# Core C's queries and keys split into bf16 parts by VectorE and ScalarE in three steps, instead of by GpSimd and VectorE side by side

## The chip, the cores and the metric

The kernel runs on the 8 cores of one Trainium2 chip, the same program on each with its own share of the batch: of 32 sequences, each core computes 4. The metric is the device time in microseconds of the slowest of the eight cores. The engines are TensorE (PE; its weight loads are shown as PEld), VectorE (DVE), ScalarE (ACT), GpSimd (POOL) and SyncE (SP), which here only issues DMAs.

## The reference, cut to what matters

The input is x of 32 x 256 x 128, fp32. Two transformer blocks follow, each with its own modulation of a LayerNorm. The parts are called A (8-head attention), B (two layers of windowed attention with rotary positions and a gated feed-forward), C (16-head attention with rotary positions, 8 numbers a head) and D (a feed-forward with weights and activations quantised to fp4). What the change touches is C:

```python
q, k, v = h @ W_q.T, h @ W_k.T, h @ W_v.T    # 16 heads of 8
q, k = rope(q), rope(k)
p = softmax(q @ k.T / sqrt(8))
x = x + ga * ((p @ v) @ W_o.T)
```

## The kernel before

**Lanes.** A core's four sequences are four lanes, written a, b, c, d (indices 0 to 3); a fifth list, s, holds the setup. Each lane has its own buffers and two PSUM banks. `lane_steps` (L200) gives a lane's list of steps from A to D, the same for every engine; an engine's branch for a step holds that engine's share of it, and many steps are empty on some engines.

**Order.** Each engine works through its instructions in order. In which order the lanes' steps stand on it is written out in `TURNS`, one string for each of the five queues: "b2 a" means two steps of lane b, then one of lane a. `in_turns` (L214) unrolls it. The strings take no part in the computation: a different string is another order of the same steps, and semaphores keep each step behind what it needs. An engine that comes to a step whose input isn't there stands until it is.

**Core C.** `C.qk`: TensorE makes the queries and, with rows swapped, their partners, and the same for keys, each a bank of 128x512. VectorE multiplies them by the rotary tables (L1447). `C.split`: the sum of the two halves is the query (or key) itself, in fp32; it is split into three bf16 parts whose sum is the number: hi is the number rounded to bf16, mid the rest rounded, lo the rest of that. The rounding is a copy into a bf16 tile. For the keys VectorE does all five instructions one after another (L1455 to L1463); for the queries GpSimd does the same five at the same time (L741 to L749), its rounding written as a multiplication by one.

`C.stack` on SP (L640 to L664): six DMAs write the parts of a lane to bounce buffers in HBM as they become ready (`C_PARTS`, L45: the count of the split's semaphore to wait for, 0 for queries or 1 for keys, and the part). Then, for each of two groups of eight heads, one DMA loads the queries' parts and three load the keys' parts into stacks of 72 rows, so that one matmul of 72 rows adds up all nine products of parts. The query's load stands first. The load of a side waits until its three writes have landed. SP issues DMAs in order, and other lanes' DMAs stand between them.

The attention itself (`c_steps`, L73): a "max" step makes the scores of a head (TensorE L783), and VectorE takes their negated maximum (L1223); "neg" splits these maxima into three parts (L1233 to L1239), "rows" turns them into rows that SP copies into the stack (L675), "weights" makes the scores again transposed with the maximum taken off (L803) and ScalarE takes their exponential (L1118), "values" multiplies by v (L820). The last step of part B before it in other lanes, which stands around it on the engines: `gate` and `up` (TensorE L901, ScalarE's Gelu L1182 behind a table load L1082, VectorE's product L1424), `down` (TensorE L1006), `out` (TensorE L989).

In the code below, `wait_ge(*is_filled(L, name))` waits for TensorE to have filled a bank and `is_taken` for it to have been read.

Of the kernel before, what the change touches and what calls it, by code (L numbers as in the profile page):

```python
# [44 lines left out]
C_PARTS = [(2, 0, 0), (2, 1, 0), (4, 0, 1), (5, 0, 2), (4, 1, 1), (5, 1, 2)]  # L45
# [131 lines left out]
def geglu_phases(l):  # L177
# [8 lines left out]
            + [("C.qk",), ("C.v",), ("C.split",)] + [("C.stack", n) for n in range(len(C_PARTS) + 2 * CGROUPS)])  # L186
# [27 lines left out]
def in_turns(turns, steps):  # L214

    at = [0] * len(steps)
    for n, runs in enumerate(turns.split()):
# [20 lines left out]
    ),  # L238
    "gpsimd": (
# [13 lines left out]
    ),  # L253
    "tensor": (
# [14 lines left out]
    ),  # L269
    "scalar": (  # L270
# [13 lines left out]
    ),  # L284
    "vector": (
# [24 lines left out]
def build(nc, ctx, a, out, n_batch):  # L310
# [23 lines left out]
    w1 = sb("w1", [P, DEPTH, 2 * HID])  # L334
    w2 = sb("w2", [P, DEPTH, 3, P])
    xpos = sb("xpos", [P, DEPTH, NT, 4, DH])
    one_col = sb("one_col", [P, 1])
    wg_q = sb("wg_q", [P, FF])
    wu_q = sb("wu_q", [P, FF])
    wd_q = sb("wd_q", [P, 3, P])  # L340
# [1274 lines left out]
```

## Time and profile before

| | |
|---|---|
| median of 3 runs | 437.85 us (437.31 to 463.75) |
| the profiled execution | 438.2 us |
| its slowest core, core 1: span | 436.4 us |
| spans of the eight cores | 430.9 to 436.4 us |
| busy on core 1: PE / DVE / ACT / POOL | 379.0 / 335.0 / 291.5 / 163.5 us |
| chain that ended last, by engine | PE 42%, DVE 26%, ACT 18%, DMA 5% |

The span goes from the first to the last instruction of a core; the execution's time is 1.8 us longer. The median is the time that the text goes by. Busy shares are means over the whole run, in which one part of the network follows another.

### The profile page before, as it was taken

Reading aid. Unit: us, or ns where it says so; the run is one execution under the profiler, and the core shown is the slowest. Engines: PE = TensorE matmul, PEld = TensorE weight load, DVE = VectorE, ACT = ScalarE, POOL = GpSimd, SP = SyncE. Lnnn points to the kernel's source line nnn. Section 1 sums busy time; section 2 is a strip of 40 time slices with the busy share of each in tenths; the row PEclk is TensorE's granted clock in tenths of the full one; section 3 lists DMA queues with packets and bytes.
Section 4 is the critical chain, followed back from the end, with each engine's and each line's share of the span. In section 5 each row is a group of like instructions: output and inputs, shape, how many; then the busy total and the mean of one; then the engine's idle time right before and its main releaser. Section 6 shows DMA issues by size and latency. Waiting matters only on the chain.

```text
span 436.4 us, 7879 instructions; the slowest of 8 cores (430.9 to 436.4 us)
## 1 busy us (share of the span) xinstructions
PE 379.0 (87%) x2433; PEld 247.0 (57%) x2433; DVE 335.0 (77%) x1135; ACT 291.5 (67%) x787; POOL 163.5 (37%) x220
## 2 busy tenths in 40 slices
PE   2889899899999989999989879978868999988666
PEld 2656667546645656567745656755634555545344
DVE  3697544698699647888699557779999579887994
ACT  1116989777998998979886998843332548885122
POOL 5001346378559625576167445624033000000000
PEclk9998999999999999999999999999978579999679
DMA  6990000000000000000000002242315500000001
GB/s 160 249 268 19 2 0 3 0 3 0 2 1 2 2 0 2 0 2 2 0 2 0 2 2 89 54 94 65 88 31 141 121 3 5 1 3 2 1 0 48
DMA packets 15452, 15.99 MB, mean 37 GB/s; under 512 B 2110, under 2 KB 13096, under 8 KB 15400
## 3 DMA queue, kind: packets, MB, share of 16 engines
q1 hardware_dynamic: 15412, 15.50, 13.6%
q8 instruction: 20, 0.33, 0.3%
q14 instruction: 20, 0.16, 0.1%
HBM read 13.30 MB, written 2.10 MB: 35 GB/s over the span
## 4 chain that ended last, share of the span: by engine, by line
PE 42%; DVE 26%; ACT 18%; DMA 5%; issue 4%; POOL 2%; SPq 1%; DVEq 0%; POOLq 0%; ACTq 0%
ACT back L1106 9%; PE banks L888 6%; PE banks L894 6%; PE banks L901 5%; PE banks L871 4%; DVE neg_c L1223 4%; PE banks L820 4%; PE banks L839 3%; PE banks L803 3%; ACT front L1118 3%; PE banks L783 3%; PE banks L989 3%; DMA front<-bounce_k 2%; DVE back L1257 2%; PE banks L857 2%
## 5 line engine op out<-in xcount | busy, mean ns | idle before, releaser
L763 POOL TENSOR_TENSOR back<-back,rz 128x256 f32<-128x256 f32 x96 | 70.6, 758 | 74.3 <-DVE rz L1272 74.1
L1118 ACT ACTIVATE front<-banks 128x512 f32<-128x512 f32 (+3 forms) x116 | 70.8, 642 | 34.5 <-PE banks L894 22.3
L1118 ACT ACTIVATE back<-banks 128x512 f32<-128x512 f32 (+1 forms) x120 | 57.1, 495 | 42.6 <-PE banks L803 21.7
L1257 DVE CUSTOM_DVE_ANT_0 back<-banks,masks 128x128 f32<-128x128 f32 x192 | 52.5, 331 | 21.4 <-PE banks L839 21.2
L717 POOL TENSOR_TENSOR rstd<-rstd,minus_half 128x2 f32<-128x2 f32 x24 | 16.8, 699 | 135.5 <-DVE rstd L1330 135.4
L1106 ACT ACTIVATE back<-back,bias,qk_rn 128x128 f32<-128x128 f32 (+1 forms) x128 | 64.9, 512 | 0.4 <-DVE bias L1266 0.3
L894 PE MATMUL banks<-wqkv_b,shifted 128*128 128x512 f32 x96 | 50.1, 616 | 2.5 <-DVEq L1397 1.6
L1223 DVE TENSOR_REDUCE neg_c<-banks 128x2 f32<-128x512 f32 x64 | 42.1, 685 | 11.7 <-PE banks L783 11.1
L723 POOL TENSOR_TENSOR back<-back 128x512 f32<-128x512 f32 x32 | 40.5, 1274 | 12.5 <-DVE back L1393 12.2
L839 PE MATMUL banks<-front 64*128 64x128 f32 (+2 forms) x384 | 40.4, 333 | 4.8 <-DVE negmax L1257 2.3
L871 PE MATMUL banks<-front 128*64 128x128 f32 (+2 forms) x384 | 37.1, 319 | 2.0 <-ACT front L1118 1.6
L839 PEld LDWEIGHTS banks<-front 64*128 64x128 f32 x384 | 26.5, 190 | 17.6 <-issue 14.1
L871 PEld LDWEIGHTS banks<-front 128*64 128x64 f32 x384 | 23.4, 136 | 22.9 <-ACT front L1118 10.7
L783 PE MATMUL banks<-front 72*128 72x256 bf16 x128 | 28.0, 321 | 7.5 <-DMA front<-bounce_k 3.7
L857 PE MATMUL banks<-ident,back 128*128 128x128 f32 x96 | 27.5, 287 | 4.5 <-POOL back L763 2.6
L901 PE MATMUL banks<-hT,early 128*128 128x256 f32 x96 | 27.6, 439 | 3.8 <-DVE front L1350 2.5
L803 PE MATMUL banks<-front 75*128 75x256 bf16 x128 | 27.4, 311 | 2.2 <-ACT back L1118 1.6
L1106 ACT ACTIVATE back<-back,negmax 128x128 f32<-128x128 f32 x64 | 28.2, 444 | 1.7 <-DVE negmax L1257 1.6
L888 PE MATMUL banks<-ident,normed 128*128 128x128 f32 x64 | 14.6, 321 | 14.1 <-DMA normed<-in_x 7.4
L859 PE MATMUL banks<-ident,back 128*128 128x128 f32 x96 | 26.2, 273 | 0.0
L858 PE MATMUL banks<-ident,back 128*128 128x128 f32 x96 | 26.2, 273 | 0.0
L901 PE MATMUL banks<-hT,w 128*128 128x256 f32 (+1 forms) x96 | 23.9, 387 | 2.0 <-ACT front L1182 1.0
(153 smaller groups left out, 781.5 us busy)
## 6 DMA issues: line engine op xcount, KB each, us to landing
front<-bounce_q SPq DMA_DIRECT2D x8, 288.0 KB
front<-bounce_k SPq DMA_DIRECT2D x24, 96.0 KB
wqkv_b<-in_wqkv_b SPq DMA_DIRECT2D x2, 768.0 KB
early<-in_wqkv_a SPq DMA_DIRECT2D x3, 256.0 KB, 6.6
bounce_q<-back SPq DMA_DIRECT2D x12, 64.0 KB, 1.8
bounce_k<-back SPq DMA_DIRECT2D x12, 64.0 KB
w<-in_w SPq DMA_DIRECT2D x2, 341.0 KB
normed<-in_x SPq DMA_DIRECT2D x4, 128.0 KB, 3.9
```

The source lines that it names most:

```text
L723: g.tensor_tensor(qk_cos[L][:, u, :], qk_cos[L][:, u, :], qk_sin[L][:, u % 2, :], ALU.add).then_inc(rotary_sum[L], 1)
L763: last = g.tensor_tensor(weights, weights, rz[L][:, two, t:t + 1].broadcast_to([P, 2, cols.stop - cols.start]), ALU.mult)
L783: last = mm(ps(L, name)[:, t * T:(t + 1) * T], q[0:C_DATA, h, t * P:(t + 1) * P], k[0:C_DATA, h, :], start=True, stop=True)
L839: last = mm(ps(L, f"S{p}.{a}")[:, cols_of(core, t)], qT[L][rows, c, t * P:(t + 1) * P], kT[L][rows, c, first_key(core, t):(t + 1) * P], st ...
L871: last = mm(acc[DH * a:DH * (a + 1), s * P:(reach, T)[s]], v_ab[L][:, s, 2 * c + a, :], probsT[L][:, a, s * reach:(reach, reach + P)[s]], ...
L888: last = tp(ps(L, name)[0:rows, col:col + P], src, ident[:])
L894: mm(ps(L, name)[:, 0:w.shape[-1]], src[:, t * P:(t + 1) * P], w, start=True, stop=True).then_inc(sem_filled(L, name), 1)
L901: last = mm(ps(L, name)[0:w.shape[-1], col:col + T], w, src, start=True, stop=True)
L1106: last = f(weights, weights, ACT.Exp, scale=scale, bias=shift[:, b, t:t + 1], accum_out=z[L][:, b, t:t + 1])
L1118: f(dst, src, func).then_inc(sem_taken(L, name), 1)
L1223: v.tensor_reduce(neg_c[L][:, C_ORDER[n], :], ps(L, name).rearrange("p (t n) -> p t n", t=NT), AX_X, ALU.max, negate=True).then_inc(sem_ta ...
L1257: last = v.tensor_tensor_reduce(pair_probs[L][:, b, mine], ps(L, name)[:, cols_of(core, t)], masks[:, 0 if core == "A" else 1, mine], -1.0 ...
```

## The change

The split becomes three steps, `C.split` 0, 1 and 2, in the lists of all engines. In step 0 VectorE makes the two sums (keys, then queries) and ScalarE rounds both to hi; in step 1 VectorE takes both rests and ScalarE rounds both to mid; in step 2 VectorE takes both lo. GpSimd has no part in it, and its column of ones goes. In the bounce writes and in the loads of the stacks the keys come ahead of the queries. All five strings of `TURNS` are new.

```diff
-C_PARTS = [(2, 0, 0), (2, 1, 0), (4, 0, 1), (5, 0, 2), (4, 1, 1), (5, 1, 2)]
+C_PARTS = [(2, 1, 0), (2, 0, 0), (4, 1, 1), (4, 0, 1), (5, 1, 2), (5, 0, 2)]
...
-            + [("C.qk",), ("C.v",), ("C.split",)] + [("C.stack", n) for n in range(len(C_PARTS) + 2 * CGROUPS)])
+            + [("C.qk",), ("C.v",), ("C.split", 0), ("C.split", 1), ("C.split", 2)] + [("C.stack", n) for n in range(len(C_PARTS) + 2 * CGROUPS)])
...
-                g, w = divmod(n - len(C_PARTS), 2)
+                g, w = (n - len(C_PARTS)) // 2, 1 - (n - len(C_PARTS)) % 2
...
-            elif phase == "C.split":
-
-                q, rest = qk_c[L][:, 0, 0, :], qk_c[L][:, 0, 1, :]
-                hi, mid, lo = (parts[L][:, 0, m, :] for m in range(3))
-                n, ones = 0, one_col[:].broadcast_to([P, T])
-
-                pool.wait_ge(*is_taken(L, "C.q"))
-                g.tensor_tensor(q, q, rest, ALU.add).then_inc(q_split_step[L], 1)
...
-                g.tensor_tensor(lo, rest, mid, ALU.subtract).then_inc(q_split_step[L], 1)
...
+            elif phase == "C.split":
+
+                k, = args
+                for w, step in ((1, k_split_step), (0, q_split_step)):
+                    if k < 2:
+                        act.wait_ge(step[L], 2 * k + 1)
+                        f(parts[L][:, w, k, :], qk_c[L][:, w, k, :], ACT.Copy).then_inc(step[L], 1)
...
-                k, rest = qk_c[L][:, 1, 0, :], qk_c[L][:, 1, 1, :]
-                hi, mid, lo = (parts[L][:, 1, m, :] for m in range(3))
...
+                k, = args
+                for w, step, name in ((1, k_split_step, "C.k"), (0, q_split_step, "C.q")):
+                    whole, rest = qk_c[L][:, w, 0, :], qk_c[L][:, w, 1, :]
+                    hi, mid, lo = (parts[L][:, w, m, :] for m in range(3))
+                    if k == 0:
+                        dve.wait_ge(*is_taken(L, name))
+                        v.tensor_tensor(whole, whole, rest, ALU.add).then_inc(step[L], 1)
+                    elif k == 1:
+                        dve.wait_ge(step[L], 2)
+                        v.tensor_tensor(rest, whole, hi, ALU.subtract).then_inc(step[L], 1)
+                    else:
+                        dve.wait_ge(step[L], 4)
+                        v.tensor_tensor(lo, rest, mid, ALU.subtract).then_inc(step[L], 1)
```

The strings, unrolled around lane c's split, the first lane to come to it (steps that are empty on the engine left out; pair steps are those of part B's attention):

```text
VectorE before: c:C.qk  c:C.split  b:pair.turn.3  a:up.1  d:pair.scores.3  d:pair.turn.2  a:down.1  a:x_of_B  a:stats.4
                c:max.0  d:pair.turn.3  c:max.1  a:normed.4  b:out.B1  c:max.2
VectorE after:  c:C.qk  b:pair.turn.3  c:C.split.0  c:C.split.1  c:C.split.2  a:up.1  d:pair.scores.3  d:pair.turn.2
                a:down.1  a:x_of_B  a:stats.4  b:out.B1  d:pair.turn.3  a:normed.4  c:max.0
ScalarE before: d:pair.turn.1  b:pair.turn.2  a:gate.1  d:pair.values.1  b:pair.values.2  c:C.v  b:pair.turn.3
                d:pair.scores.3  b:pair.values.3
ScalarE after:  c:C.v  d:pair.turn.1  b:pair.turn.2  a:gate.1  c:C.split.0  d:pair.values.1  c:C.split.1  b:pair.values.2
                b:pair.turn.3  b:pair.values.3  d:pair.scores.3
TensorE before: a:down.1  b:pair.values.3  d:pair.turn.2  a:tok.4  c:max.0  c:max.1  b:out.B1  c:max.2  d:pair.values.2  c:max.3
TensorE after:  a:down.1  b:pair.values.3  d:pair.turn.2  a:tok.4  b:out.B1  c:max.0  c:max.1  d:pair.values.2
VectorE, lane a, after: a:C.qk  b:normed.3  a:C.split.0  c:max.2  a:C.split.1  d:out.B1  c:max.3  a:C.split.2
VectorE, lane b, after: b:C.qk  b:C.split.0  b:C.split.1  c:max.11  b:C.split.2
VectorE, lane d, after: d:C.qk  a:max.8  d:C.split.0  b:max.0  b:max.1  d:C.split.1  d:C.split.2
SP before: lane c's 6 writes and 4 loads, lane a's 6 writes and 2 loads, c:rows.0, lane a's last 2 loads, ...
SP after:  lane c's 6 writes and 4 loads, lane a's 6 writes and 4 loads, c:rows.0, ...
```

## Rows read from the trace of the kernel before

**Rows 1.** Cores: span and mean granted TensorE clock

```profile
core 1: 436.4 us, clock 0.949
...
core 4: 430.9 us, clock 0.964
```

**Rows 2.** Busy time by stretch, core 1: us; PE, PEld, DVE, ACT, POOL busy; clock

```profile
275.00:290.00 15.00, 11.00 (x80) 8.15 (x80) 9.91 (x31) 10.30 (x26) 6.68 (x10) 1.00 0.48 102
290.00:305.00 15.00, 13.35 (x84) 9.85 (x82) 14.58 (x38) 5.72 (x12) 6.21 (x9) 1.00 0.17 51
305.00:320.00 15.00, 12.39 (x69) 9.02 (x70) 13.89 (x35) 5.50 (x11) 2.52 (x4) 1.00 0.23 66
320.00:335.00 15.00, 12.09 (x61) 5.97 (x59) 14.01 (x35) 3.98 (x12) 5.28 (x9) 0.66 0.36 101
335.00:350.00 15.00, 13.59 (x83) 7.81 (x84) 9.94 (x19) 6.98 (x13) 0.41 (x1) 0.61 0.49 112
```

**Rows 3.** The same view, core 4

```profile
335.00:350.00 15.00, 13.77 (x128) 7.32 (x125) 13.62 (x26) 10.14 (x22) 1.48 (x3) 1.00 0.45 118
```

**Rows 4.** Groups by line and shape, DVE: the key split

```profile
L1459 DVE TENSOR_TENSOR back<-back 128x256 f32<-128x256 f32 x4 | 2.9, 725 | 0.1
L1463 DVE TENSOR_TENSOR back<-back 128x256 bf16<-128x256 f32 x4 | 2.5, 635 | 0.1
L1455 DVE TENSOR_TENSOR back<-back 128x256 f32<-128x256 f32 x4 | 2.3, 567 | 0.1
L1457 DVE CAST back<-back 128x256 bf16<-128x256 f32 x4 | 2.1, 528 | 0.1
L1461 DVE CAST back<-back 128x256 bf16<-128x256 f32 x4 | 2.1, 528 | 0.1
```

**Rows 5.** Groups by line and shape, POOL: first and last line of the query split

```profile
L741 POOL TENSOR_TENSOR back<-back 128x256 f32<-128x256 f32 x4 | 2.9, 729 | 16.1 <-DVE back L1447 16.1
...
L749 POOL TENSOR_TENSOR back<-back 128x256 bf16<-128x256 f32 x4 | 2.7, 684 | 0.3
```

**Rows 6.** Timeline, DVE: start, us, line, operation, [idle <- releaser]

```profile
274.88 0.90 DVE L1455 TENSOR_TENSOR back<-back 128x256 f32<-128x256 f32 x1
...
277.94 0.84 DVE L1463 TENSOR_TENSOR back<-back 128x256 bf16<-128x256 f32 x1
...
280.37 1.27 DVE L1424 SCALAR_TENSOR_TENSOR front<-banks,columns,front 128x256 f32<-128x256 f32 x3 [1.49 <-PE banks L901]
...
289.27 0.69 DVE L1223 TENSOR_REDUCE neg_c<-banks 128x2 f32<-128x512 f32 x1 [2.08 <-PE banks L783]
...
309.34 0.69 DVE L1223 TENSOR_REDUCE neg_c<-banks 128x2 f32<-128x512 f32 x1 [0.70 <-PE banks L783]
...
323.24 0.29 DVE L1457 CAST back<-back 128x256 bf16<-128x256 f32 x1
323.57 0.43 DVE L1459 TENSOR_TENSOR back<-back 128x256 f32<-128x256 f32 x1
```

**Rows 7.** Timeline, ACT around lane c

```profile
277.01 1.28 ACT L1082 ACT_TABLE_LOAD   x1
278.31 1.19 ACT L1182 ACTIVATE front<-banks,columns 128x256 f32<-128x256 f32 x3
```

**Rows 8.** Groups by line and shape, ACT: takes of 128x256

```profile
L1118 ACT ACTIVATE back<-banks 128x256 f32<-128x256 f32 x56 | 20.9, 379 | 20.5 <-PE banks L871 14.3 <-PE banks L888 5.6
```

**Rows 9.** Timeline, SP queue: first key loads of lane c

```profile
281.97 1.24 SPq L663 DMA_DIRECT2D front<-bounce_k  x3
```

**Rows 10.** Chain that ended last, in order of time: start, us, what

```profile
282.79 6.00 DMA front<-bounce_k
...
304.06 4.80 DMA front<-bounce_k
```

**Rows 11.** Timeline, PE

```profile
288.84 0.61 PE L783 MATMUL banks<-front 72*128 72x256 bf16 x4 [2.67 <-DMA front<-bounce_k]
289.28 1.89 PE L989 MATMUL banks<-back,wo_b 128*128 128x256 f32 x8
```

More of the change, by code:

```diff
@@ L336, in build @@
     xpos = sb("xpos", [P, DEPTH, NT, 4, DH])
-    one_col = sb("one_col", [P, 1])
     wg_q = sb("wg_q", [P, FF])
@@ L691, in _ @@
         g.memset(ss_bias[:], 0.5 * math.log(SS_SCALE))
-        g.memset(one_col[:], 1.0)
         for L in range(LANES):
@@ L733, in phase_step @@
                                 ALU.mult).then_inc(keys_scaled[L], 1)
-            elif phase == "C.split":
-                q, rest = qk_c[L][:, 0, 0, :], qk_c[L][:, 0, 1, :]
-                hi, mid, lo = (parts[L][:, 0, m, :] for m in range(3))
-                n, ones = 0, one_col[:].broadcast_to([P, T])
-                pool.wait_ge(*is_taken(L, "C.q"))
-                g.tensor_tensor(q, q, rest, ALU.add).then_inc(q_split_step[L], 1)
-                pool.wait_ge(q_split_step[L], n + 1)
-                g.tensor_tensor(hi, q, ones, ALU.mult).then_inc(q_split_step[L], 1)
-                pool.wait_ge(q_split_step[L], n + 2)
-                g.tensor_tensor(rest, q, hi, ALU.subtract).then_inc(q_split_step[L], 1)
-                pool.wait_ge(q_split_step[L], n + 3)
-                g.tensor_tensor(mid, rest, ones, ALU.mult).then_inc(q_split_step[L], 1)
-                pool.wait_ge(q_split_step[L], n + 4)
-                g.tensor_tensor(lo, rest, mid, ALU.subtract).then_inc(q_split_step[L], 1)
         def core_step(L, core, part, n):
@@ L1449, in phase_step @@
             elif phase == "C.split":
-                k, rest = qk_c[L][:, 1, 0, :], qk_c[L][:, 1, 1, :]
-                hi, mid, lo = (parts[L][:, 1, m, :] for m in range(3))
-                n = 0
-                dve.wait_ge(*is_taken(L, "C.k"))
-                v.tensor_tensor(k, k, rest, ALU.add).then_inc(k_split_step[L], 1)
-                dve.wait_ge(k_split_step[L], n + 1)
-                v.tensor_copy(hi, k).then_inc(k_split_step[L], 1)
-                dve.wait_ge(k_split_step[L], n + 2)
-                v.tensor_tensor(rest, k, hi, ALU.subtract).then_inc(k_split_step[L], 1)
-                dve.wait_ge(k_split_step[L], n + 3)
-                v.tensor_copy(mid, rest).then_inc(k_split_step[L], 1)
-                dve.wait_ge(k_split_step[L], n + 4)
-                v.tensor_tensor(lo, rest, mid, ALU.subtract).then_inc(k_split_step[L], 1)
+                k, = args
[11 more added lines that the diff above has]
+                        v.tensor_tensor(lo, rest, mid, ALU.subtract).then_inc(step[L], 1)
             elif phase == "C.tok":
```

120 rows, old and new, of the table TURNS are left out of this document.

## The prediction

> **What bounds the kernel now.** I read the list of cores first. The slowest, core 1, spans 436.4 us at a mean granted clock of 0.949; core 4 needs 430.9 us at 0.964 [rows 1]. The program is the same on both, so the reader sees that 5.5 us hang on the clock that TensorE is granted, and that a change here is judged by the core that fares worst.
>
> Next I read the busy time by stretch [rows 2], since one mean over the run would hide that its limit changes. From 275 to 290 us no engine is full: TensorE works 11.00 of 15 us, VectorE 9.91, ScalarE 10.30. From 290 to 335 VectorE is the bound: 14.58, 13.89 and 14.01 of 15 us, 94% of the time, while ScalarE works some 5 of 15. After that TensorE is, at a clock of 0.66 and then 0.61, near its lower level of 1.2 GHz where 1.00 is 2.4. Core 4 has 1.00 in the stretch 335 to 350 and does 128 matmul records there instead of 83 [rows 3]. So three things price an edit of core C's split: VectorE's time between 290 and 335 us, any standing of VectorE or TensorE before that, and the clock.
>
> Then the chain that ended last and the timelines: in this stage the chain goes from lane c's split over its bounce buffers into the loads of the stacks, whose last pieces are 6.00 us in lane c and 4.80 us in lane a [rows 10]. TensorE stands 2.67 us for lane c's stack at 288.84 [rows 11], VectorE 2.08 us for the scores that follow [rows 6].
>
> **What is removed and added.** GpSimd loses 20 instructions, five a lane, of 0.68 to 0.73 us [rows 5], some 3.5 us a lane. They ran beside VectorE's key split, so their time is not on the path. What they did cost is VectorE's speed: with GpSimd beside it, lane c's add took 0.90 and its last subtraction 0.84 us; in lane b, where GpSimd had finished, a subtraction took 0.43 and a rounding 0.29 us [rows 6].
>
> VectorE had 20 instructions in five groups of 2.3, 2.1, 2.9, 2.1 and 2.5 us, together 11.9 us [rows 4]. It now has six a lane, adds and subtractions for keys and queries, with nobody beside them: 24 x 0.43 = 10.3 us. That is 1.6 us less. Lane c's share is 3.80 us (from 274.88 to 278.78 with the gaps left out) against 6 x 0.43 = 2.58, so 1.2 of the 1.6 fall where VectorE waits anyway [rows 2, 6]. I count 0.4 us.
>
> ScalarE gets 16 roundings. The trace has no SBUF copy of that shape on it; the nearest row is its take of 128x256 from a bank, 0.38 us [rows 8]. A bound below is the 0.29 of VectorE's rounding [rows 6], a bound above the 0.73 of GpSimd's add of that shape [rows 5]; with four of them in a lane's chain, the ends are 0.4 us less and 1.4 us more in lane c. I take 0.38: 6.1 us in all. From 290 to 335 us ScalarE is idle two thirds of the time and that hides them; without that cover they would cost the 6.1.
>
> **Lane c: the split in three steps has a hole.** VectorE's step 0 (two adds) starts at 274.88 as before and ends at 275.74. Its step 1 needs the first roundings, and ScalarE's list has lane a's Gelus ahead of them: a table load from 277.01 to 278.29 and three Gelus up to 279.50 [rows 7]. Two short takes of lane c's values are also moved ahead of these; I put them at 0.45 together, between nothing and two times 0.38. So the roundings begin at 279.95. From here: keys' hi until 280.33, queries' until 280.71; VectorE's two subtractions until 281.2; on ScalarE a take of lane d (0.38), then keys' mid until 281.5 and queries' until 281.85; VectorE's last two subtractions until 282.3. A hand-over within VectorE is 0.04 us (323.53 to 323.57) [rows 6], and I take no more from engine to engine; the bound above is the 0.43 from TensorE's start at 288.84 to VectorE's at 289.27, which holds a matmul too [rows 6, 11], and would add 1.6 us over four hand-overs. Before, lo was there at 278.78 [rows 6]. That is 3.5 us later.
>
> Behind VectorE's waiting instruction stand lane a's up product (before at 280.37, where VectorE had itself stood 1.49 us for TensorE) and lane d's scores; it moves by 2.0 us and not by 3.5, as part of the new standing replaces the old.
>
> The DMA part: before, 10.0 us passed from lo (278.78) to the first scores (288.84) [rows 6, 11]. The key loads are now issued ahead of the query load. Their three issues take 1.24 us [rows 9] and run while the queries' bounce lands, but the one query load then ends the row; the bytes are the same. I take 0.3 us off, between nothing and the 1.2 us by which lane a's last piece is shorter than lane c's [rows 10]. Lane c's stack is thus 3.2 us later, at 292.0. SP's list is otherwise harmless: lane c's first negated rows now stand behind lane a's four loads, which are issued before those rows exist.
>
> What covers it: TensorE's new list puts lane b's output product, 1.89 us [rows 11], ahead of lane c's first scores instead of behind them, and ScalarE's list feeds it earlier. The net loss is 3.2 - 1.9 = 1.3 us. VectorE has two short steps pulled forward in the same way, and I give it the same 1.3.
>
> **Lanes a, b, d.** Here the three steps lie between other steps of VectorE, and ScalarE is mostly free. Lane a's split is spread around two score maxima and two residual adds, so its lo comes some 2.6 us later than before, and the standing of 0.70 us before its first maximum at 309.34 [rows 6] grows. The lag there lies between 1.3 (nothing added) and 2.6; I take 2.0. Lane b's split is listed earlier than before, right behind its products, and lane d's is tied to lane b's stack; by the lists the two cancel.
>
> **Sum.** From 310 to 335 us VectorE is the bound, so the lag stays: 2.0 - 0.4 = 1.6 us. The profiled execution took 438.2 us (436.4 of span and 1.8 around it); that gives 439.8. It lies 0.35 above the median of 437.85, so the forecast is 439.4 us. A measurement of this kernel can tell about 2% from no change, below 429.1 or above 446.6.
>
> All five order lists are written anew. I compared them step by step: of the steps that TensorE, VectorE and ScalarE carry out in both, 98% move by at most five places, with a mean of 1.0 to 1.3. So I price the rest of the order at nothing, and give it 2.5 us to either side, the size of one standing such as the 2.67 us before lane c's scores [rows 11].
>
> The Trainium skill speaks against moving the roundings. "ScalarE: Activation LUTs", section Rules for kernel authors, has simple elementwise work belong on VectorE, which it calls up to about three times faster per element. The trace agrees in direction, 0.29 against 0.38 us [rows 6, 8]. By that rule the roundings left on VectorE would be 16 x 0.29 = 4.6 us of its time, more than the 1.6 us gained, but would spare lane c its 3.5 us. The same section budgets about 2.7 us for a switch of table set; the row shows 1.28 [rows 7], and the measurement decides. With 2.7 lane c's roundings would come 1.4 us later and the sum would be 440.8, an estimate from that page.
>
> **Rivals.**
> 1. *The hole is paid whole.* The roundings wait behind the Gelus and nothing pulled forward helps, since TensorE's and VectorE's lists have one entry point after it. Then 3.5 us stay, less 0.4: 438.2 + 3.1 - 0.35 = 441.0. For it: VectorE has no slack from 290 on [rows 2]. Against it: the 1.89 us product is ready work. The skill's rule of the paragraph above would lead here too.
> 2. *The hole is covered.* ScalarE is free sooner, or the stack's transfer sets the time anyway; only VectorE's gain of 1.6 stays: 436.2. For it: both engines stood 2 to 2.7 us there before [rows 6, 11]. Against it: ScalarE's table load is on record.
> 3. *Faster by the clock.* The lower clock between 335 and 350 us is gone on every core, as on core 4 [rows 2, 3]: 439.4 - 5.5 = 433.9. For it: one core shows it, and a shorter VectorE part feeds TensorE more evenly. Against it: all eight cores must get it, and nothing in the change brings TensorE new work.
> 4. *Slower by over 2%.* The standing before lane c's scores comes at 290 us, TensorE's clock falls there instead of at 320, and the stretches 290 to 320 get the 0.66 and 0.61 of 320 to 350 [rows 2]. TensorE's 13.35 + 12.39 = 25.7 us of work then take 25.7 / 0.635 = 40.5 us, 10.5 more than the 30: 439.4 + 10.5 = 449.9. It decides if the granted clock of 290 to 305 us is no longer 1.00. Against it: the 2.67 us of standing before left it at 1.00 [rows 2, 11].
> 5. *The change is not what moves the time.* The new lists are, somewhere else in the run: 437 to 442 on most draws, at the ends 433 and 446.
>
> **Chances and range.** Forecast (438 to 441) 0.40; rival 1, 0.15; rival 2, 0.15; rival 3, 0.13; rival 4, 0.07; rival 5, 0.10. The range 433.0 to 446.0 takes in all but rival 4 and the tails of 3 and 5. Faster by over 2% needs rival 3 together with a lucky order: 0.04. Slower by over 2% is rival 4 and the upper tail of rival 1 with a worse clock: 0.09. Within 2%: 0.87.
>
> **What would show it.** Right: adds and subtractions of 128x256 on VectorE near 0.43 us in all four lanes; 16 roundings of some 0.38 us on ScalarE; VectorE standing some 4 us at lane c's step 1, released by ScalarE behind the Gelus; lane c's first scores near 292 us behind lane b's output product; VectorE still above 90% from 295 to 335. Wrong: subtractions that stay at 0.8 us (then GpSimd was not the reason), roundings far from 0.38, lane c's stack no later than 289 us, or a lag at 310 us that is gone by 335. If the clock by stretch differs on the slowest core, the forecast misses by that, not by the split.

## The result, and the profile after

The changed kernel takes 443.57 us (median), the kernel before in the same measurement 437.72: a ratio of 1.0133, 95% interval 1.0108 to 1.0159. That is 5.8 us more, where the forecast of 439.4 said 1.6: inside the range of 433.0 to 446.0, above the 438 to 441 of the forecast itself, and within 2%. All ratios in this text leave out executions in which the cores of one die ran at a lowered clock. The profiled execution took 443.8 us. Its cores:

```profile
core 0: 434.5 us, clock 0.961
...
core 5: 442.0 us, clock 0.942
```

Core 5 is the slowest, 5.6 us beyond core 1 of before [rows 1]. Its busy time by stretch, in the columns of [rows 2]:

```profile
275.00:290.00 15.00, 10.65 (x72) 7.47 (x70) 9.79 (x33) 10.62 (x25) 4.86 (x7) 1.00 0.27 72
290.00:305.00 15.00, 12.52 (x68) 9.52 (x68) 9.39 (x27) 6.06 (x14) 1.05 (x3) 0.77 0.21 52
305.00:320.00 15.00, 10.99 (x47) 7.68 (x48) 11.49 (x30) 4.10 (x9) 1.31 (x2) 0.79 0.41 93
320.00:335.00 15.00, 10.85 (x57) 6.97 (x56) 14.11 (x32) 5.95 (x14) 0.69 (x1) 0.84 0.16 44
335.00:350.00 15.00, 14.06 (x106) 7.76 (x105) 13.47 (x34) 7.46 (x18) 0.00 (x0) 0.84 0.45 111
```

Set beside [rows 2], VectorE has lost its full stretches: 9.39 and 11.49 us from 290 to 320, where it had 14.58 and 13.89. TensorE's clock there is 0.77 and 0.79 instead of 1.00, and it completes 68 + 47 records instead of 84 + 69. From 320 to 350 the clock is 0.84 where it was 0.66 and 0.61, so part comes back. The loss is made between 275 and 320 us.

The split itself, by groups (line, shapes, count | busy us, mean ns | idle time of the engine before them):

```profile
L1440 DVE TENSOR_TENSOR back<-back 128x256 f32<-128x256 f32 x8 | 3.4, 467 | 0.0
L1443 DVE TENSOR_TENSOR back<-back 128x256 f32<-128x256 f32 x8 | 3.0, 418 | 3.3 <-ACT back L1167 3.3
L1446 DVE TENSOR_TENSOR back<-back 128x256 bf16<-128x256 f32 x8 | 3.0, 420 | 0.3
...
L1167 ACT ACTIVATE back<-back 128x256 bf16<-128x256 f32 x16 | 5.8, 414 | 0.0
```

The prices hold: 0.42 us for a subtraction with no GpSimd beside it, 9.4 us for VectorE's 24, 5.8 us for ScalarE's sixteen roundings, which overlap a little (a mean of 0.41, 0.36 each back to back). What VectorE stands for them, 3.3 us, is nearly all one hole in lane c. Its two sides, VectorE first and then ScalarE (start, us):

```profile
274.87 1.15 DVE L1440 TENSOR_TENSOR back<-back 128x256 f32<-128x256 f32 x2
279.08 0.76 DVE L1443 TENSOR_TENSOR back<-back 128x256 f32<-128x256 f32 x2 [3.07 <-ACT back L1167]
279.99 0.76 DVE L1446 TENSOR_TENSOR back<-back 128x256 bf16<-128x256 f32 x2
...
276.26 1.28 ACT L1058 ACT_TABLE_LOAD   x1
277.55 1.19 ACT L1158 ACTIVATE front<-banks,columns 128x256 f32<-128x256 f32 x3
278.64 0.71 ACT L1167 ACTIVATE back<-back 128x256 bf16<-128x256 f32 x2
279.54 0.75 ACT L1167 ACTIVATE back<-back 128x256 bf16<-128x256 f32 x2
```

VectorE has its sums at 276.0 and stands 3.07 us while ScalarE loads lane a's Gelu table and does the Gelus; lo ends at 280.75 where it ended at 278.78 [rows 6]. Then the loads and the scores (SP's queue and TensorE, by the timeline):

```profile
284.25 1.23 SPq L656 DMA_DIRECT2D front<-bounce_k  x3
285.58 0.84 SPq L651 DMA_DIRECT2D front<-bounce_q  x1
...
285.79 1.89 PE L965 MATMUL banks<-back,wo_b 128*128 128x256 f32 x8
291.62 1.03 PE L759 MATMUL banks<-front 72*128 72x256 bf16 x4 [3.93 <-DMA front<-bounce_q]
...
314.22 1.04 PE L759 MATMUL banks<-front 72*128 72x256 bf16 x4 [2.99 <-DMA front<-bounce_q]
```

and the longest pieces there of the chain that ended last:

```profile
285.58 5.99 DMA front<-bounce_q
...
307.95 6.22 DMA front<-bounce_q
```

Lane b's output product does run ahead of the scores, at 285.79, and TensorE still stands 3.93 us behind it, 1.26 more than before [rows 11]. The fair point to compare is the one where the product and the first two heads' scores are all done: 291.17 before [rows 11], 292.65 now, 1.5 us later. The last piece in the chain is now a query load of 6 us, where it was a key load [rows 10]. In lane a TensorE stands 2.99 us; before, it stood 1.03 there:

```profile
308.91 0.39 PE L783 MATMUL banks<-front 72*128 72x256 bf16 x2 [1.03 <-DMA front<-bounce_k]
```

The lag of the slowest cores is 2.8 us at lane c's first scores, 5.3 at lane a's and 5.6 at the end.

A single slowest core is a matter of luck, so from here on I also use the middle of the eight cores (the median of what the timeline of each core gives): first scores of lane c at 286.6 before and 291.0 after, lane a's lo at 299.7 and 303.0, lane a's first score maximum at 308.8 and 313.3, span 434.1 and 439.7. The point where product and two heads' scores are done is 290.8 before and 291.9 after, 1.2 us later.

### The profile page after: what moved, and what is told of

It is laid out like the page before. It is cut to its first block, busy times and chain, and to the rows that moved or that the text cites. A ratio compares the mean times of both kernels' runs of the same rounds, so it can differ in the third digit from the quotient of the medians.

```text
span 442.0 us, 7878 instructions; the slowest of 8 cores (434.5 to 442.0 us)
## 1 busy us (share of the span) xinstructions
PE 382.1 (86%) x2433; PEld 249.9 (57%) x2433; DVE 332.2 (75%) x1139; ACT 295.9 (67%) x803; POOL 149.6 (34%) x199
## 4 chain that ended last, share of the span: by engine, by line
PE 50%; DVE 22%; ACT 18%; DMA 5%; issue 3%; SPq 1%; POOL 0%; DVEq 0%; ACTq 0%
PE banks L864 7%; ACT back L1082 6%; PE banks L870 6%; PE banks L877 5%; PE banks L815 5%; PE banks L847 5%; PE banks L965 4%; PE banks L796 3%; PE banks L759 3%; ACT back L1094 3%; DMA front<-bounce_q 3%; DVE back L1240 3%; PE banks L779 3%; ACT L1058 2%; DVE neg_c L1206 2%
## 5 line engine op out<-in xcount | busy, mean ns | idle before, releaser
L847 PE MATMUL banks<-front 128*64 128x128 f32 (+2 forms) x384 | 38.3, 324 | 3.0 <-ACT front L1094 2.9
L759 PE MATMUL banks<-front 72*128 72x256 bf16 x128 | 27.0, 325 | 10.8 <-DMA front<-bounce_q 6.9
L779 PE MATMUL banks<-front 75*128 75x256 bf16 x128 | 25.7, 299 | 3.0 <-ACT back L1094 2.4
L877 PE MATMUL banks<-hT,w 128*128 128x256 f32 (+1 forms) x96 | 25.1, 402 | 3.1 <-ACT front L1158 3.1
```

The source lines that it names most:

```text
L759: last = mm(ps(L, name)[:, t * T:(t + 1) * T], q[0:C_DATA, h, t * P:(t + 1) * P], k[0:C_DATA, h, :], start=True, stop=True)
L847: last = mm(acc[DH * a:DH * (a + 1), s * P:(reach, T)[s]], v_ab[L][:, s, 2 * c + a, :], probsT[L][:, a, s * reach:(reach, reach + P)[s]], ...
L877: last = mm(ps(L, name)[0:w.shape[-1], col:col + T], w, src, start=True, stop=True)
```

## The experiments

Two theories stood at the start. Theory 1: lanes c's and a's stacks come late, through the hand-over to ScalarE and through the order of the loads. Theory 2: the new lists cost the time somewhere else. A third came from the clocks above. The column "lo c" is the end of lane c's split, "scores c" its first scores and "lo a" lane a's end, all for the middle core, in us.

| kernel | ratio to before, 95% | lo c | scores c | lo a |
|---|---|---|---|---|
| before | 1 | 277.3 | 286.6 | 299.7 |
| after | 1.0133 (1.0108 to 1.0159) | 280.5 | 291.0 | 303.0 |
| e5: new split, old lists and DMA order | 1.0254 (1.0214 to 1.0294) | 282.0 | 292.3 | 307.0 |
| e11: e5 with the roundings on VectorE | 1.0038 (1.0010 to 1.0067) | 276.7 | 286.7 | 299.0 |
| e3: after, roundings on VectorE | 1.0097 (1.0059 to 1.0136) | 278.5 | 289.6 | 302.0 |
| e7: e3 with the old DMA order | 1.0060 (1.0029 to 1.0091) | 278.7 | 287.6 | 299.0 |
| e12: after with the old DMA order | 1.0120 (1.0068 to 1.0173) | 280.6 | 290.9 | 303.0 |
| e6: before with the new DMA order | 1.0096 (1.0063 to 1.0129) | 277.2 | 287.1 | 299.9 |
| e2: after, lane c's roundings earlier | 1.0104 (1.0054 to 1.0155) | 277.7 | 289.4 | 300.5 |
| e8: after, TensorE kept busy | 1.0076 (1.0045 to 1.0107) | 280.5 | 290.7 | 300.9 |
| e9: e7, lane d's split together | 1.0100 (1.0058 to 1.0142) | 278.3 | 287.7 | 299.0 |
| e10: e9, TensorE kept busy | 1.0078 (1.0044 to 1.0112) | 277.6 | 287.5 | 298.5 |

### The hand-over to ScalarE: e5 and e11

e5 has the new split, its three steps in a loop at the place of the old one, and the lists and the DMA order of before; only ScalarE's entries for lanes b and d moved a few places up. In the list of steps, against the changed kernel:

```diff
-("C.split", 0), ("C.split", 1), ("C.split", 2)
+("C.split",)
```

> The new split in the old order lists with the old DMA order: VectorE's three steps stand together, ScalarE's roundings stand where the old lists had the empty split step (in lanes b and d one or two steps earlier, ahead of exponentials). Theory 1: VectorE stands in lane c behind the Gelus for 4 us or more, and the time is 440 us or above (440 to 445). Theory 2: 438 us.

It cost 2.5%, more than the full change. VectorE's idle time at the rests in the whole run (groups):

```profile
L1436 DVE TENSOR_TENSOR back<-back 128x256 f32<-128x256 f32 x8 | 3.0, 422 | 11.3 <-ACT back L1160 11.2
```

and lane c's part of it (timeline):

```profile
280.46 0.76 DVE L1436 TENSOR_TENSOR back<-back 128x256 f32<-128x256 f32 x2 [5.07 <-ACT back L1160]
```

11.2 us of standing, against 3.3 with the new lists. The kernel with the same split and DMA order in the new lists (e12) is at 1.0120, so the new lists hold the waits down. e11 takes ScalarE out, with the lists of before untouched; the roundings stand on VectorE, right behind its step of the same number:

```diff
-f(parts[L][:, w, k, :], qk_c[L][:, w, k, :], ACT.Copy)
+v.tensor_copy(parts[L][:, w, k, :], qk_c[L][:, w, k, :])
```

> The kernel before with its own lists and DMA order and the whole split on VectorE, its sixteen roundings too (40 instructions of 128x256 in a lane's three steps together, none on GpSimd or ScalarE). Lane c's lo part should end near 279 us as before (the split took 3.8 us so in the other lists, and 3.9 before). Theory 1 (stack times, DMA order and clock make the loss): 436.5 to 439.5, as before. Rival (VectorE's extra work in the lanes' stages is paid whole, half of 40 instructions at 0.3 to 0.4 us against what it did before): 441 or more.

1.0038: of e5's 2.5%, the hand-over to ScalarE is 2.2. The rival of e11's expectation falls. Lane c's split on core 1 of e11:

```profile
273.57 0.76 DVE L1442 TENSOR_TENSOR back<-back 128x256 f32<-128x256 f32 x2
274.25 0.49 DVE L1452 CAST back<-back 128x256 bf16<-128x256 f32 x2
274.65 0.75 DVE L1445 TENSOR_TENSOR back<-back 128x256 f32<-128x256 f32 x2
275.33 0.49 DVE L1452 CAST back<-back 128x256 bf16<-128x256 f32 x2
275.73 0.75 DVE L1448 TENSOR_TENSOR back<-back 128x256 bf16<-128x256 f32 x2
```

Ten instructions, keys and queries, in 2.91 us. Before, VectorE's five for the keys alone took 3.90 us beside GpSimd [rows 6].

### The same in the new lists: e3 and e2

e3 makes the same edit in the changed kernel.

> The changed kernel with all 16 roundings on VectorE, behind its adds and subtractions in the same steps, nothing of the split on ScalarE. Theory 1: lane c's lo is there 2.4 us earlier (some 278.3 us instead of 280.75), since nothing waits behind the Gelus; VectorE gets 16 x 0.29 = 4.6 us of work but stood 8 us more between 290 and 320 us; the time falls to 441 us (440 to 442). Theory 2: 443.6. Rival (VectorE is the bound and the roundings are paid whole): 446 to 448.

The ratio falls from 1.0133 to 1.0097, some 60% of what theory 1 wanted; the intervals overlap. The queue of SP and TensorE on its slowest core:

```profile
283.42 0.84 SPq L651 DMA_DIRECT2D front<-bounce_q  x1
...
291.26 1.03 PE L759 MATMUL banks<-front 72*128 72x256 bf16 x4 [3.58 <-DMA front<-bounce_q]
```

Between the slowest cores, the query load is issued 2.16 us sooner than after the change (285.58), and the scores come 0.36 us sooner. On the middle cores the load is issued 2.1 us sooner and the scores come 1.4 us sooner. So part of what is won ahead of the loads is lost in them, and most of it on the slowest core.

e2 keeps ScalarE and puts lane c's roundings ahead of lane a's Gelus:

```diff
 # TURNS["scalar"], unrolled
+c:C.split.0  c:C.split.1  a:gate.1
-a:gate.1  c:C.split.0 ... c:C.split.1
```

> The changed kernel with ScalarE's first two steps of lane c's split moved ahead of lane a's Gelus. Theory 1a (the hole behind the Gelus is what lane c loses): lane c's lo part ends near 279.2 us instead of 280.75, its first scores come some 1.5 us sooner (290.1) and the time falls to 441 or less. Theory 1b (the loads of the row share the queue, and the query load of the first half lands with the last of them; the run with the roundings on VectorE had lo at 279.3 and first scores at 291.3): the first scores move by under 0.5 us and the time stays at 442.5 to 444. Theory 2 (the lists elsewhere): 443 to 444.

Lane c's lo came 2.8 us sooner and the time 0.3%: neither 1a's 441 (it took 442.1) nor 1b's standing loads. ScalarE and TensorE on its slowest core:

```profile
278.73 1.19 ACT L1146 ACTIVATE front<-banks,columns 128x256 f32<-128x256 f32 x3
...
279.62 2.93 PE L865 MATMUL banks<-hT,w 128*128 128x256 f32 x6 [2.66 <-ACT front L1146]
...
289.29 1.89 PE L953 MATMUL banks<-back,wo_b 128*128 128x256 f32 x8
291.02 0.60 PE L747 MATMUL banks<-front 72*128 72x256 bf16 x4
```

The hole has moved. The Gelus are 1.2 us later, so TensorE stands 2.66 us for a bank that they read; its next six records take 2.93 us, at a mean granted clock of 0.77 in the stretch 275 to 290. Lane b's output product comes at 289.29 instead of 285.79, and the scores, listed behind it, now wait for TensorE's order and no longer for a load.

### The order of the DMAs: e6, e7, e12, e1

e6 is the kernel before with two lines changed (the new ones):

```diff
+C_PARTS = [(2, 1, 0), (2, 0, 0), (4, 1, 1), (4, 0, 1), (5, 1, 2), (5, 0, 2)]
+g, w = (n - len(C_PARTS)) // 2, 1 - (n - len(C_PARTS)) % 2
```

> The kernel before with the DMA order alone changed (keys ahead of queries in the writes and in the loads). If the order costs what the traces differ in (0.8 us of lane c, 1.3 us of lane a): 438.5 to 440.5, first scores of lane c on the slowest core near 289.6, released by the query load. If the order is worth nothing or the 0.3 us gain of the prediction: 437 to 438.

1.0096: some 4 us, more than expected, and no gain. Core 6, its slowest, waits for the query load, as expected, though sooner than I had put it:

```profile
287.35 1.04 PE L783 MATMUL banks<-front 72*128 72x256 bf16 x4 [2.52 <-DMA front<-bounce_q]
```

The middle core's first scores are only 0.5 us late, and from lo to them it takes 9.2 us as before, so the trace finds a small part of the 4. e7 and e12 undo the order (queries first) in e3 and in the changed kernel.

> The changed kernel with the sixteen roundings on VectorE and the DMA order of before (queries ahead of keys). Theory 1 (both the hole and the order of the loads delay lane c): lo ends near 279.2, first scores near 289.5 on the slowest core and near 288 on the median one, the granted clock between 290 and 305 us is 1.00 on most cores, and the time is 436 to 440. Theory 2 (the lists cost it elsewhere): 442 to 444 whatever lane c does.

> The changed kernel with the DMA order of before alone, taken once more. Theory 1 by what the other runs showed of the order (0.4% to 1%): 440 to 442. If the order is worth nothing here: 443 to 444.

e7 is 0.4% under e3 (the intervals overlap). Its lane c is 1.0 us late at the scores, its lane a level with before, and its clock from 290 to 305 us is 1.00 on all eight cores; that agrees with theory 1 (the time, 440.9, is between the two forecasts). e12 is 0.1% under after, which is nothing, and its scores come as late (290.9): with ScalarE's roundings in the chain, no effect of the order was found, while with VectorE's the middle cores went from 10.9 us between lo and scores (e3) to 9.3 (e7). e1 was e12's kernel in an earlier measurement.

> The changed kernel with the old DMA order: queries ahead of keys in the bounce writes and in the stack loads. Theory 1 (the stacks of lanes c and a come late, by the split in three steps and by the query load that now ends the row): from lo to the first scores 10.0 us in lane c and 9.0 in lane a, as in the kernel before, instead of 10.9 and 10.3; the time 441.5 us (440.5 to 442.5) instead of 443.6. Theory 2 (the new order lists cost the time, somewhere else): 443.6, no change.

Its times lay between 447 and 468 us, too far apart for a ratio. Its trace has 9.7 us from lane c's lo to the first scores on the middle cores, e12's has 10.5, for one and the same kernel.

### The clock: e8 and e10

e8 gives TensorE products of constants where it stands, into the bank that the scores then overwrite: three in lane c, two in lane a. TensorE's wait for that bank now comes ahead of its wait for the stack. They came out at 0.49 us each, half of what I had reckoned.

```diff
+wait_free(pe, L, name)
+for _ in range({2: 3, 0: 2}.get(L, 0) if n == 0 else 0):
+    mm(ps(L, name)[:, 0:T], wo_b[:, 1, 0, :], wqkv_b[:, 1, 0:T], start=True, stop=True)
 if n % CGROUP == 0:
-    g = n // CGROUP
-    pe.wait_ge(stack_loaded[g][L], 16 * STACK_DMAS[g])
-wait_free(pe, L, name)
+    pe.wait_ge(stack_loaded[n // CGROUP][L], 16 * STACK_DMAS[n // CGROUP])
```

> The changed kernel with three products of constants (about 0.95 us each, into the bank that the scores then overwrite) ahead of lane c's first scores and two ahead of lane a's, where TensorE stands and waits for the loads. The scores come no sooner. Clock theory (the fall of the granted clock between 290 and 320 us, which follows the standing, carries a good part of the loss): clock 0.9 to 1.00 there and a time of 437 to 441. Standing theory (the late data alone): clock as it will, time 443 to 444.5.

Lane c's scores came no sooner (290.7 for 291.0), and the time fell by 0.6%, to an interval just clear of that of the changed kernel. The windows of two of e8's cores (header: core and columns; clock third from the end):

```profile
core 0: us, PE busy (x) PEld busy (x) DVE busy (x) ACT busy (x) POOL busy (x), PEclk, DMA share, GB/s
290.00:305.00 15.00, 12.80 (x82) 9.64 (x83) 12.90 (x35) 7.28 (x16) 1.75 (x3) 1.00 0.24 63
305.00:320.00 15.00, 12.33 (x67) 8.81 (x66) 14.07 (x34) 4.41 (x9) 0.69 (x1) 1.00 0.28 73
...
core 1: us, PE busy (x) PEld busy (x) DVE busy (x) ACT busy (x) POOL busy (x), PEclk, DMA share, GB/s
290.00:305.00 15.00, 12.78 (x68) 9.81 (x68) 8.72 (x23) 5.34 (x12) 0.69 (x1) 0.77 0.21 43
```

Six of its eight cores have 1.00 from 290 to 305 us; in the changed kernel none had more than 0.89. Core 0 does 82 records there, core 1, at 0.77, 68. VectorE's wait for TensorE behind lane c's first maximum shows what that is worth; core 5 after the change, then core 0 of e8 (e8's core 1, at 0.77, still waits 2.05):

```profile
295.00 0.49 DVE L1306 BATCH_NORM_STATS2 stats<-banks 128x6 f32<-128x128 f32 x2 [2.05 <-PE banks L864]
...
292.25 0.49 DVE L1307 BATCH_NORM_STATS2 stats<-banks 128x6 f32<-128x128 f32 x2 [0.81 <-PE banks L865]
```

With the clock up, lane a's lo ends at 300.9 instead of 303.0, and its first maximum comes at 310.3 instead of 313.3. Nothing but TensorE's idle time was touched: the fall of the clock behind the standing costs the changed kernel about 2.5 us (0.7 to 4.3 by the two intervals).

That is not simply a share of the 5.8 us, for the kernel before has such a fall too. Core 1, its slowest, on which the prediction rests, kept 1.00 behind lane c's stand [rows 2]; the other seven cores had 0.50 to 0.84 from 288 to 292 us. Core 4, which stood 2.47 us:

```profile
core 4: us, PE busy (x) PEld busy (x) DVE busy (x) ACT busy (x) POOL busy (x), PEclk, DMA share, GB/s
288.00:292.00 4.00, 4.00 (x12) 2.65 (x13) 2.13 (x7) 0.00 (x0) 1.40 (x2) 0.50 0.05 11
```

After the change all eight cores have it, and later: 0.77 to 0.89 from 290 to 305 us, where the eight had 0.85 to 1.00 before. A second fall is new: from 305 to 320 us all eight had 1.00 before, and seven have 0.78 to 0.89 after. What the constants would give the kernel before was not run.

### The lists: e4, e9, e10

e4 is the old split and DMA order in the new lists.

> The new order lists with the old split (GpSimd for the queries, VectorE for the keys, all of it in step 0) and the old DMA order. Theory 1: lane c's and lane a's stacks are as early as before, and the time is that of before, 438 us (436.5 to 439.5). Theory 2: 443 us, the lists carry the loss.

1.0372 (1.0322 to 1.0422) says little of the lists. The new string of GpSimd was written with nothing to do in the split, and lane a's split stood behind other steps there:

```profile
318.22 1.03 PE L777 MATMUL banks<-front 72*128 72x256 bf16 x4 [7.12 <-DMA front<-bounce_k]
```

The better comparison is e7 with e11, which differ in the lists alone: 1.0060 and 1.0038, intervals overlapping. In all kernels with the new lists lane d's lo is late (338.6 us in e7, 334.9 before, middle cores). e9 puts its steps together on VectorE's list, right behind `d:C.v`.

> The kernel with the roundings on VectorE and queries ahead of keys in the DMAs, and lane d's three steps of the split put together on VectorE's list, right behind its product's sums. In that kernel lanes c and a were level with the kernel before, and lane d's lo part ended 3.6 us later (337.9 against 334.3, middle of the cores). If lane d's lateness carries what is left of the loss (0.6%): lo near 335.5, time within 0.3% of before (437 to 439.5). If it is covered by the rest of the lanes' stages: no change, 440 to 441.5.

Lane d's lo came at 336.5 and the time did not fall, so that was not the cost. e10 adds the constants (one and two) to e9:

> As the run with lane d's split together, and one product of constants ahead of lane c's first scores and two ahead of lane a's, where TensorE stands for 1 and 2 us. Clock theory: granted clock 1.00 between 290 and 320 us on most cores, and 1 to 2 us under that run, 435 to 438.5, which would be level with the kernel before or below it. Standing theory: the same time as that run.

1.0078 against 1.0100, inside both intervals: no verdict, and not below before. No kernel of this study beat the kernel before.

## Where the prediction was right and where it missed, point by point

The direction was right, and the time lies in the range; but that is owed to the width of the range, as the sum of 1.6 us stands against 5.8. The step that failed is the lag in lane a.

- **VectorE's saving** was right in kind: 24 instructions, 9.4 us for the 10.3 forecast. So was ScalarE's price, 5.8 us for 6.1. "I count 0.4 us" of gain was never seen in the time, since VectorE was not full from 290 to 320 any more; its forecast of above 90% from 295 to 335 missed too.
- **The hole in lane c** was right in place and cause. It was forecast at 3.5 us and measured at 2.0 (lo 280.75 for 278.78) on the slowest cores, 3.2 on the middle ones. The roundings began at 278.64 and not at 279.95, for ScalarE came to the table load 0.75 us sooner than before [rows 7], and lane c's two takes, put at 0.45, were done before it.
- **The DMA part**: no gain was found. "I take 0.3 us off": from lo to first scores it took 10.87 us instead of 10.06, with the query load last. But with the old order it takes as long (10.5 in e12 for 10.6, middle cores), so the 0.8 us is not shown to be the order's. e6 puts the order alone at 1%. How much of that acts inside the new kernel the runs leave between 0.1% (e12) and 0.4% (e7).
- **"What covers it"** held. I let lane b's 1.89 us pay for that much of the lag. The scores came 2.8 us later, but with the product already behind them: TensorE stood 1.26 us more than before, and was 1.5 us behind once both were done (1.2 on the middle cores). The forecast was 1.3.
- **Lane a is the step that failed**: "I take 2.0", measured 5.3 at its first scores on the slowest cores, 4.5 at its first maximum on the middle ones. I had the lag grow only by the split's own steps. The runs show the clock in its place: with the stands filled (e8) the lag at that maximum is 1.5 us. The hand-over and the order of the loads stand behind it: without them (e7) that maximum comes at 308.6, no later than before. The clock was my rival 4, held unlikely since 2.67 us of standing had left it at 1.00; that row is core 1's alone, and the other seven cores of the kernel before show the fall. On the slowest core it fell at 290 instead of 320, to 0.77 to 0.79 and not to the 0.66 and 0.61 that I reckoned with, and 320 to 350 got some back. The prediction's last sign named this: a clock that differs by stretch on the slowest core.
- **"So the lag stays"**, from VectorE as the bound, failed with it: VectorE was not full, and on the middle cores the lag went from 4.5 at lane a's maximum to 6.9 at lane d's lo and 5.6 at the end. In e8 it still grew from 1.5 at that maximum to 3.8 at the end; what adds that is open.
- **The lists elsewhere**, priced at nothing: e7 and e11 cannot be told apart. They do more for the change than I saw: without them the same split costs 2.5% (e5) instead of 1.2% (e12).

The Trainium skill's rule that I cited, in "ScalarE: Activation LUTs", section Rules for kernel authors, that simple elementwise work belongs on VectorE, agrees in direction with e11 beside e5: 1.0038 and 1.0254. Its factor of up to three is stated for bf16; for these fp32 tiles the runs show 0.36 against 0.245 us (half of 0.49). But the cost was the place in ScalarE's queue, not its speed, for a rounding there took 0.36 us.

Taken step by step from after to before, the 1.33% goes: roundings to VectorE 0.36 (e3), DMA order 0.37 (e7), lists 0.22 (e11), the rest 0.38, GpSimd's half of the old split among it. The first two are clear of their uncertainty only together, the lists are not, and the rest is (0.10 to 0.67). Other orders of the steps give other shares: the DMA order alone, taken first, gives 0.13 (e12). Left open: why e6 costs 1% while its stacks are hardly late, and why e11 is slower than before at all when its lanes c and a are level.

## What to carry to other kernels

Work that is free on an idle engine is not free if two engines must hand it to and fro: price each hand-over by what stands ahead of it in the other queue. Read a clock on all cores before it goes into a forecast: the core that was read here was the one exception of eight. And a longer stand of TensorE has two prices, the stand and the clock behind it; a few products of constants tell them apart. To price a change by them, the kernel before has to get them too.

## What was not expected of the hardware

- VectorE alone does the whole split in 2.91 us (e11), faster than half of it beside GpSimd (3.90); a pair of casts took 0.49 us there, and one took 0.53 on the mean before [rows 4]. The Trainium skill, "SBUF — State Buffer", section SBUF: two separate sides, has GpSimd and a VectorE instruction with two inputs in SBUF share one pair of ports that one of them holds for a whole instruction while the other waits; the two figures agree with that in direction.
- A load issued 2.16 us sooner landed 0.36 us sooner on the slowest core (e3); on the middle cores, 2.1 us sooner gave 1.4. The eight loads were the same; what held it is not shown.
- TensorE's clock fell to 0.77 after a stand of 3.93 us, and stayed at 1.00 on six of eight cores when 1.5 us of such a stand were filled. In the kernel before it stayed at 1.00 after 2.67 us on core 1 and was at 0.50 after 2.47 us on core 4, so the length of that one stand does not decide it.
